# Decoder layer: the order of the self attention's and the cross attention's ends within a step

## The edit

On VectorE `cross_mix` becomes the first of the two woven stages and `cross_out` is taken ahead of `self_out_then_gate`. On TensorE the transposition of `o_round` and the cross projection stand ahead of the transposition of `attn` and the output product; both still stand ahead of the shared expert's product into `ps_a`. On ScalarE the copy of `oint_t` stands ahead of that of `attn_t`. No operation is added or taken away, and GpSimd's and the DMA queues' lists stay as they are.

```diff
 # TensorE, one step
                     shared_up(ps_b, ((0, P), (P, P)), d)
+                if live(i, 3):
+
+                    free(pe, S["exp_route"], c.n)
+                    free(pe, S["rank_read"], c.n - 1)
+                    transposed(ps_c, o_round, S["oint_ready"], S["oint_t_mm"], c)
                 if live(i, 1):
                     free(pe, S["sh_down_sb"], a_.n - 3)
                     transposed(ps_a, attn, S["attn_ready"], S["attn_t_mm"], a_)
                 if live(i, 3):
-
-                    free(pe, S["exp_route"], c.n)
-                    free(pe, S["rank_read"], c.n - 1)
-                    transposed(ps_c, o_round, S["oint_ready"], S["oint_t_mm"], c)
+                    product(ps_c, DIM, oint_t, wp_t, S["oint_t_sb"], S["proj_mm"], c)
                 if live(i, 1):
                     pe.wait_ge(S["attn_t_sb"], a_.n + 1)
                     for k in range(KC):
                         mm(ps_a[:, 0:DIM], attn_t[:, k], wout[:, k], start=(k == 0), stop=False)
                     mm(ps_a[:, 0:DIM], ones_b[:], bias3[:, QKV:QKV + DIM], start=False,
                        stop=True).then_inc(S["attn_mm"], 1)
-                if live(i, 3):
-                    product(ps_c, DIM, oint_t, wp_t, S["oint_t_sb"], S["proj_mm"], c)
                 if in_loop(d, i, 4):
                     if i is None or i <= TILES:
                         alone(pe, S["resid_ready"], d.n + 4, S["pe_waited"])
 # ScalarE
                     keys_out(a_, 0, range(ROW_HEADS))
-                    out_of(flat(attn_t), ps_a[:, 0:DIM], S["attn_t_mm"], S["attn_t_sb"], a_)
                 if live(i, 3):
                     ints_out(oint_t, ps_c, S["oint_t_mm"], S["oint_t_sb"], c)
+                if live(i, 1):
+                    out_of(flat(attn_t), ps_a[:, 0:DIM], S["attn_t_mm"], S["attn_t_sb"], a_)
 # VectorE
-                those((self_attend, a_, 1), (cross_mix, c, 3))
-                those((cross_softmax, b, 2), (router, d, 4), (self_out_then_gate, a_, 1), (cross_out, c, 3),
+                those((cross_mix, c, 3), (self_attend, a_, 1))
+                those((cross_softmax, b, 2), (router, d, 4), (cross_out, c, 3), (self_out_then_gate, a_, 1),
                       (place, e, 5))
```

## What the kernel has to compute

```python
x = _layernorm(x + attn(x, Wqkv, bqkv, Wout, bout))        # attention of 16 heads among the 16 heads of one token
x = _layernorm(x + xattn(x, ctx, wq, bq, wkv, bkv, wp, bp))
x = _layernorm(x + moe(x, Wg, W1, W3, W2, Ws1, Ws3, Ws2))

# attn: x is (tokens, 256); q, k, v are (..., heads, 16), masked causally over heads
out = softmax(q @ k.T / sqrt(16), masked) @ v               # the einsum 'bsm,mhd->bshd' puts the heads on the sequence axis
y   = out @ Wout + bout
# xattn: 16 heads, 64 rows of context
o   = softmax(q @ k.T * scale) @ v
y   = _qdq(o) @ _qdq(wp).T + bp                             # _qdq: round(x / s) * s with s = max|x| / 127 per token
# moe: 16 experts, 4 chosen per token within 2 of 4 groups, and a shared expert
y   = sum_e(combine[t, e] * W2[e](silu(W1[e] x) * W3[e] x)) + Ws2(silu(Ws1 x) * Ws3 x)
```

## Where the time went without the edit

| | |
|---|---|
| median of 3 runs | 1071.68 us (1069.28 to 1072.26) |
| profiled execution | 1068.35 us, span 1066.6 us |
| TensorE matmul busy | 916.7 us, 86% of the span |
| VectorE busy | 754.2 us, 71% |
| GpSimd busy | 664.9 us, 62% |
| ScalarE busy | 535.1 us, 50% |
| chain that ended last | TensorE 71%, VectorE 9%, DMA 7%, ScalarE 5% |

### Its profile

The page is one execution under the profiler, slowest core; times in us unless marked ns, Lnnn a source line. Parts: engine busy times, 40 slices in busy tenths (PEclk is TensorE's granted clock), DMA queues, the critical chain, the costliest instruction groups (busy, mean ns, idle before and its releaser), DMA issues.

```text
span 1066.6 us, 25291 instructions
## 1 busy us (share of the span) xinstructions
PE 916.7 (86%) x6554; PEld 698.3 (65%) x6585; DVE 754.2 (71%) x2777; ACT 535.1 (50%) x1336; POOL 664.9 (62%) x794
## 2 busy tenths in 40 slices
PE   3689949999999999999997687999999999999900
PEld 1467738777777777777775475777777777777700
DVE  5588929898988989898898534556565556565553
ACT  0357637777777777777776222222222222222214
POOL 3754727787777778777774443666565656666643
PEclk9899969999999999999998588999999999999955
DMA  3041742212212122221321145565656665666576
GB/s 114 26 162 52 234 128 77 83 63 75 76 63 90 57 82 67 72 78 62 101 66 57 47 139 111 102 109 103 109 100 109 102 108 102 109 101 110 87 254 232
DMA packets 88199, 107.17 MB, mean 100 GB/s; under 512 B 10615, under 2 KB 78938, under 8 KB 87771
## 3 DMA queue, kind: packets, MB, share of 16 engines
q1 hardware_dynamic: 59939, 65.61, 20.9%
q0 software_dynamic: 26880, 36.32, 18.6%
q10 hardware_dynamic: 1296, 4.19, 1.0%
HBM read 52.57 MB, written 53.51 MB: 99 GB/s over the span
## 4 chain that ended last, share of the span: by engine, by line
PE 71%; DVE 9%; DMA 7%; ACT 5%; issue 3%; SPq 2%; POOL 1%; ACTq 0%; POOLq 0%; DVEq 0%
PE ps_a L761 11%; PE ps_qkv L750 8%; PE ps_score L750 8%; PE ps_qkv L491 5%; PE ps_c L590 4%; PE ps_a L691 4%; PE ps_qkv L562 4%; PE ps_kv L720 3%; PE ps_a L617 3%; PE ps_c L728 3%; PE ps_score L547 3%; PE ps_kv L513 3%; DMA out_rows<-k_blk 3%; PE ps_a L608 2%; DMA sum_rows<-base 2%
## 5 line engine op out<-in xcount | busy, mean ns | idle before, releaser
L1092 POOL DMA_INDIRECT sum_rows<-prod,sum_row x144 | 223.4, 1551 | 162.8 <-DVE sum_row L1528 118.4
L1036 POOL TENSOR_TENSOR prod<-qk 128x256 f32<-128x256 f32 (+3 forms) x128 | 192.8, 1538 | 15.3 <-ACT qk L793 15.3
L1044 POOL DMA_INDIRECT sorted_rows<-x,pos x128 | 126.6, 989 | 38.2 <-issue 37.3
L761 PE MATMUL ps_a<-w,c_prob_t 88*128 x576 | 148.2, 379 | 0.7 <-DVE c_prob_t L1520 0.7
L761 PEld LDWEIGHTS ps_a<-w,c_prob_t 88*128 88x128 f32 x576 | 108.7, 189 | 39.6 <-issue 10.4
L793 ACT ACTIVATE k_blk<-ps_kv 128x256 f32<-128x256 f32 x144 | 55.3, 384 | 119.1 <-PE ps_kv L720 119.1
L1217 DVE TENSOR_REDUCE ps_qkv<-prod 128x16 f32<-128x256 f32 (+3 forms) x128 | 98.6, 816 | 11.4 <-POOL prod L1036 11.4
L750 PE MATMUL ps_qkv<-w,k_blk 128*128 x288 | 98.3, 464 | 0.0
L750 PE MATMUL ps_score<-w,k_blk 128*128 x288 | 97.8, 462 | 0.0
L819 ACT ACTIVATE k_blk<-ps_kv,k_bias_blk,k_scale_blk 128x128 f32<-128x128 f32 x256 | 95.4, 455 | 0.1
L1537 DVE TENSOR_SCALAR prod<-ps_a,hit_gate 128x256 f32<-128x256 f32 x144 | 69.6, 484 | 32.9 <-PE ps_a L761 31.6
(11 more groups left out here) (244 smaller groups left out, 2205.3 us busy)
## 6 DMA issues: line engine op xcount, KB each, us to landing
k_blk<-sorted_rows SPq DMA_DIRECT2D x144, 133.0 KB, 2.1
w<-in_w SPq DMA_DIRECT2D x3, 2816.0 KB
w<-sum_rows SPq DMA_DIRECT2D x14, 512.0 KB, 6.9
xt_in<-in_x_t SPq DMA_DIRECT2D x32, 128.0 KB, 2.4
ctx_in<-in_ctx_t SPq DMA_DIRECT2D x32, 128.0 KB
x_in<-in_x SPq DMA_DIRECT2D x32, 128.0 KB, 2.2
sum_rows<-x SPq DMA_DIRECT2D x32, 128.0 KB, 2.2
sum_rows<-base SPq DMA_DIRECT2D x28, 128.0 KB, 2.5
```

The source lines that it names most:

```text
L761: last = mm(ps_a[:, 0:DIM], hidden_t[0:HALF, (c - 1) % 2, j], w2[:, j, bass.ds(e_before * DIM, DIM)], start=(j == 0), stop=(j == 1))
L1036: last = g.tensor_tensor(products(t, r), q[:, 4 * r:4 * r + 4].unsqueeze(2).broadcast_to(shape), k[:, 0:m].unsqueeze(1).broadcast_to(shape ...
L1044: g.indirect_dma_start(out=sorted_dram, out_offset=bass.IndirectOffsetOnAxis(ap=pos[:, t.ring, j:j + 1], axis=0), in_=x2[:, t.ring], in_of ...
L1092: g.indirect_dma_start(out=sum_dram[c % SUMS], out_offset=bass.IndirectOffsetOnAxis(ap=sum_row[:, k:k + 1], axis=0), in_=down[:, k], in_of ...
```

## Timing with the edit

Run time went up by 2.2%.

The changed kernel took 1094.82 us (median of 5 runs, 1087.82 to 1095.42) against 1071.68 us before (median of 5 runs, 1069.28 to 1074.87): a ratio of 1.0218, 95% interval 1.0196 to 1.0239, so it is about 23 us slower. The profiled execution of the changed kernel has a span of 1086.1 us. Its lines moved by one behind the changed orders: L1257 of before is L1258, L691 and L692 are L693 and L694.

The account below looks back on a forecast made before the run. TensorE's list was taken to bound the first stage. The product pair's 0.2 us and the bare read's 0.65 us gave some 0.85 us in each of 28 steps, 24 us in all: 1095 us, range 1079 to 1106 us.

Parts of the forecast that it names:

- TensorE's list sets the pace: First stage: TensorE busy 16.20 of a 16.90 us step, so whatever makes it wait inside a step is paid in full.
- the other reading: First stage, a follow-up's rival: VectorE's list sets the changed kernel's pace; step near 17.7 us, total near 1094 us.
- the read would stand bare for about 0.65 us: Ahead of the shared expert's product into ps_a: TensorE waits for resid's whole read, 0.41 us and a semaphore either side.
- the self attention's result would come 0.4 us later on VectorE, and the cross mix hardly earlier: VectorE's woven block: attn about 0.4 us later (0.26 and 0.41 us, partly overlapped), o_round hardly earlier.
- the pair of products: TensorE: ends 0.2 us later, the late chain less the present 0.66 us of waits, filled in part.
- 0.85 us in 28 steps, 24 us: First stage: total loss for the 28 steps with the shared expert's product into ps_a.
- The other side: First stage: early o_round fills 0.66 us of waits in 28 steps, resid's read covered; 1053 us; chance of faster 0.08.

## Review

### Why the prediction was right

The prediction was 1095 us; measured were 1094.82 us, 2.2% slower than before. The main cause is that TensorE, whose list sets the pace of the first stage, waits in every step (one tile of 128 tokens) for VectorE to read the self attention's product out of ps_a, the operation resid, before it may write the shared expert's product there. Before the change the cross projection, 1.03 us long, stood between the two and covered that read; the change put it ahead of both. TensorE then sat idle for 0.68 us in front of that product in each step. With the next tile's query and key product placed in that gap, and all else left as changed, the kernel took 1074.07 us against 1070.56 us for the kernel before, and the step fell from 17.78 to 17.04 us, 16.91 being that of the kernel before. The smaller cause is the swap of VectorE's two chains: with it alone undone in the changed kernel the step is 17.41 us.

Point by point:

- That TensorE's list sets the pace was read from its 16.20 us of busy time in a step of 16.90. It held: the move of one product on TensorE alone gave back 0.74 of the 0.87 us that a step had gained, with VectorE's list in the same order and attn as late as before that move. VectorE's 15.23 us of busy time in the same step were close enough to make the other reading possible; the chain of waits after the change even runs through VectorE. Only the experiment settled it.
- That the read would stand bare for about 0.65 us was sized as its 0.41 us and a semaphore on either side. The trace has 0.11 us from the output product's end to the read, 0.42 us of read, and 0.15 us to the next product: 0.68 us. Before the change that product even began 0.07 us ahead of the projection's end, so this stretch grew by 0.75 us.
- That the self attention's result would come 0.4 us later on VectorE, and the cross mix hardly earlier, held for the first; the second even came later: 3.26 us from the first operation of the cross mix (c_inv) to the end of attn, the self attention's result, became 3.68 us, and the end of o_round, the cross mix's result, went from 2.92 to 3.14 us. So this step had the cross mix wrong, in sign if little in size. Taking a chain first in a woven block moved it by one place in each turn. c_inv waits for TensorE, a wait that the self attention's causal mask used to fill, and the cross mix's maximum (omax) came ahead of the shift on which the self attention's exponential hangs.
- That the pair of products, output product and cross projection, would end 0.2 us later was a little too much: 0.12 us (6.39 to 6.51 us after c_inv). Two effects stand against each other in it. With VectorE's old order put back in the changed kernel the pair ended 0.25 us sooner than before, since the transposition and projection of the cross mix filled TensorE's wait for attn; the later attn took back more than that. That version, with the read still bare, took 1081.99 us, a step of 17.41 us.
- 0.85 us in 28 steps, 24 us, was the sum; 0.87 us a step (0.12 and 0.75) and 23.1 us between the medians were measured.
- The other side, a gain because the cross chain fills TensorE's 0.66 us of waits, fell on both of its conditions. The cross chain came later and not earlier, and nothing else covered the read. The 0.25 us that the filled waits did give when VectorE's order was put back are less than the bare read costs.

The two parts of the change nearly add up: the new order of VectorE's chains alone lengthens a step by 0.43 us (1087.38 us for the kernel, of which some 4 us belong to the slower operation told below), the other orders without it by 0.50 us (1081.99 us), both by 0.87 us. The 0.06 us that are missing may be that part of the later attn falls where TensorE works on the cross mix; no run shows this by itself. VectorE's old order together with the covered read was not run either.

The Trainium skill, "PSUM — Partial Sum Buffer", section "Engine vs sequencer instructions", says that the queues of ScalarE, VectorE and GpSimd are strict first-in first-out and that TensorE's matmuls start and complete in program order. For TensorE the trace agrees: in the changed kernel the next tile's product came only after the product that waited 0.68 us for resid, and it ran during that read, without a wait, once it was written ahead.

### What to carry to other kernels

Before two pieces of work on the pacing engine are swapped, look at what stands between the write of a buffer and the next write of the same buffer: work in that place hides another engine's read, and moving it away lays the read bare in full (here 0.42 us of read and 0.26 us on its two sides). If such work has to move, put other work of the same engine in its place that is ready by then. In woven chains the order of the stages moves each by one place in a turn, and the stage that opens the block should not be the one that waits: swapping VectorE's two chains, and nothing else, cost 0.43 us a step here.

### What was not expected of the hardware

With VectorE's two chains swapped in the kernel before and nothing else changed, o_round, the same operation on tiles of the same size, took, in the profiled execution, 0.26 us in the steps up to 299 us and 0.48 to 0.52 us in every one of the 16 steps after them up to 578 us, and the step went from 17.34 to 17.61 us with no change in the program. It lies in time under GpSimd's first indirect store of a step, which took 1.06 us in nearly all of them: o_round started 0.47 to 0.62 us after that store in the early steps and 0.62 to 0.67 us after it in the late ones, and in the late ones the second store took 1.17 us instead of 0.98. In the early steps o_round ended 0.18 us or more ahead of the store's end; in all 16 late ones it ended 0.08 to 0.10 us behind it, as if held until the store was done. The same shows in one step of the kernel with the next tile's product moved ahead: started 0.64 us after the store, o_round took 0.51 us and ended 0.09 us behind it, and the second store took 1.17 us. In the changed kernel it stayed at 0.26 us in the same stretch, starting 1.21 to 1.26 us after the store; in the kernel before it took 0.34 us in all but one step of that stretch, where it took 0.61 us and again ended 0.09 us behind the store.

The Trainium skill, "SBUF — State Buffer", section "Who interferes with whom", says that VectorE in a two-port mode, which a tensor_scalar may enter, and GpSimd share a pair of ports as an exclusive lock, and whoever issues first blocks the other. The late steps fit that; the early ones fit it only if the store takes the ports some 0.6 us after its start, since o_round then ran beside it at full speed. No run here took GpSimd's stores away, so it stays an argument. If it is so, a shift of some 0.05 us between two engines can lock a pipeline into a slower step, here by 0.27 us.
